# The first two query tiles in two parts of the keys, VO before the FFN weights, and the FFN one slot later

### What is the reference?

```python
def layer(x, Q, K, VO, weight):            # x: 4 x 4096 x 1024, Q and K: 64 x 1024
    n = layernorm(x)
    scores = (n @ Q.T) @ (n @ K.T).T / 32  # rank 64
    x = x + softmax(scores) @ (n @ VO)
    h = layernorm(x)
    w_scale = mean(abs(weight)) + 1e-8
    w_quant = clip(round(weight / w_scale), -1, 1)
    a_scale = max(abs(h), axis=-1) + 1e-8
    a_quant = round(clip(h / a_scale * 127, -128, 127))
    return x + (a_quant @ w_quant.T) * (w_scale * a_scale / 127)
```

### What was edited?

The keys of query tiles 0 and 1 are taken in two parts, A (keys 0 to 2047) and B (the others). Part A has its own maximum (`negmax_part`), exponentials and transposes (into `PTA`, in the room of `wq`), and its PV result goes to `OA`, scaled by exp of the difference of the two maxima (`factor`, `evict_first`); VectorE adds it to part B's (`combine`). TensorE's order becomes A0, A1, B0, B1, then slots 2 to 15. The first PV matmuls of A0 stand ahead of the last projection. VO is loaded when the last x tile has landed, ahead of the weights, and the weights are issued between the transposes of tiles 0 and 1. The FFN of tile t runs in slot t + 3 instead of t + 2, so one more FFN tile stands behind the last slot. The last x tile is normalised on VectorE, which also evicts two of the transposed tiles. The two constant rows of xkT and xqT are gone. The diff is cut to its core.

```diff
-S_LAG = 7
-S_STEP = {min(4 * j + 7, NT): j for j in range(NG - 1)}
...
-FF_LAST = NQ - 5
-WTOT_POS = 6
...
+NE = 2
...
+S_LOOP = {7: (0, 0), 11: (0, 1), 15: (0, 2), 19: (0, 3), 23: (0, 4), 27: (0, 5), 30: (1, 0), 31: (1, 1)}
...
+S_AT = {("A", 0, 6): (1, 4), ("A", 0, 7): (1, 5), ("A", 1, 0): (1, 6), ("A", 1, 1): (1, 7)}
+S_AT.update({("A", 1, 2 + p): (2, p) for p in range(4)})
+S_AT.update({("A", 1, 7): (2, 4), ("B", 0, 0): (2, 5), ("B", 0, 1): (2, 6), ("B", 0, 2): (2, 7)})
+S_AT.update({("B", 1, 1 + 2 * p): (3, p) for p in range(4)})
+S_AT.update({("", 2, p): (3, 4 + p) for p in range(4)})
+S_AT.update({("", 2, 7 + p): (4, p) for p in range(8)})
+S_AT.update({("", 3, 4 + p): (5, p) for p in range(8)})
+S_AT.update({("", t, 1 + p): (t + 2, p) for t in range(4, NQ - 2) for p in range(8)})
+PHASES = [("A", 0), ("A", 1), ("B", 0), ("B", 1)] + [("", t) for t in range(2, NQ)]
...
+V_AT = {("B", 1, 2 + c): (0, c) for c in range(6)}
+V_AT.update({("", 2, c - 6): (0, c) for c in (6, 7)})
+V_AT.update({("", 2, 5 + c): (1, c) for c in range(DC)})
+V_AT.update({("", t, 2 + c): (t - 1, c) for t in range(3, NQ) for c in range(DC)})
+FF_LAST = NQ - 6
+F_AT = {("", t + 3, 8 + j): (t, j) for t in range(FF_LAST + 1) for j in range(DC)}
+WTOT_AT = ("", 2, 3)
...
+def o_bank(kind, t, h):
+    return {("A", 0): 2, ("A", 1): 0, ("B", 0): 4, ("B", 1): 2}.get((kind, t), 0) + h
...
-        KQT = P[:, 0:DC * 128]
+        KQT = wq[:, 0:DC * 128]
+        OA = [wq[:, 5120:7168].bitcast(F32), wq[:, 1024:3072].bitcast(F32)]
+        PTA = [wq[:, 1024 + 2048 * t:1024 + 2048 * (t + 1)] for t in range(NE)]
...
-            for q in range(4):
-                turn_p(0, q)
+            turn_p(0, 0)
+            turn_p(0, 1)
+            turn_p(1, 0)
+            turn_p(1, 1)
+            turn_p(0, 2)
+            turn_p(0, 3)
+            for j in (2, 3, 4):
+                weight(j)
+            turn_p(1, 2)
+            turn_p(1, 3)
+            for j in (5, 6, 7, 0, 1):
+                weight(j)
             load(0)
             load(1)
             turn_o(0, 0)
-            for q in range(4):
-                turn_p(1, q)
-            for t in range(1, NQ):
+            turn_p(2, 0)
+            turn_p(2, 1)
+            turn_o(0, 1)
+            turn_p(2, 2)
+            turn_p(2, 3)
+            turn_o(1, 0)
...
+            for i in range(NT - 1):
+                if i == NT - 4:
+                    e.wait_ge(d_x[(NT - 1) % NX], 16 * ((NT - 1) // NX + 1))
+                    e.dma_start(out=VOc[:].rearrange("p (c f) -> p c f", f=1024),
+                                in_=vo.rearrange("(c p) f -> p c f", p=128)).then_inc(d_vo, 16)
                 e.wait_ge(d_x[i % NX], 16 * (i // NX + 1))
                 e.wait_ge(v_nmr, i // 2 + 1)
                 e.tensor_scalar(out=xn[:, 1024 * i:1024 * (i + 1)], in0=xs[i % NX], scalar1=rstd[:, i:i + 1],
                                 scalar2=nmr[:, i:i + 1], op0=OP.mult, op1=OP.add).then_inc(g_xn, 1)
-            e.wait_ge(d_P[3], 16)
-            e.dma_start(out=VOc[:].rearrange("p (c f) -> p c f", f=1024),
-                        in_=vo.rearrange("(c p) f -> p c f", p=128)).then_inc(d_vo, 16)
...
+            def negmax_part(t):
+                e.wait_ge(v_s, S_POS[t, 3] + 1)
+                e.tensor_reduce(out=nma[:, t:t + 1], in_=pmax[:, NG * t:NG * t + 4], axis=AX, op=OP.max,
+                                negate=True).then_inc(v_nma, 1)
...
+            def normalise_last():
+                i = NT - 1
+                e.wait_ge(v_nmr, NT // 2)
+                e.tensor_scalar(out=xn[:, 1024 * i:1024 * (i + 1)], in0=xs[i % NX], scalar1=rstd[:, i:i + 1],
+                                scalar2=nmr[:, i:i + 1], op0=OP.mult, op1=OP.add).then_inc(v_xn, 1)
...
+            normalise_last()
+            keep_scores(0, 5)
+            evict_xT(NT - 3)
+            keep_scores(1, 0)
+            evict_xT(NT - 1)
+            keep_scores(1, 1)
+            keep_scores(0, 6)
+            keep_scores(1, 2)
+            keep_scores(1, 3)
+            negmax_part(1)
+            keep_scores(0, 7)
             negmax(0)
+            for j in range(4, NG):
+                keep_scores(1, j)
+            negmax(1)
+            for j in range(NG):
+                keep_scores(2, j)
+            negmax(2)
+
+            def combine(t, h):
+                e.wait_ge(t_pv, 2 * t + h + 1)
+                e.wait_ge(a_oa, 2 * t + h + 1)
+                if t:
+                    e.wait_ge(d_O[h], 16 * t)
+                e.tensor_tensor(out=O[:, 512 * h:512 * h + 512], in0=pb[o_bank("B", t, h)][:],
+                                in1=OA[t][:, 512 * h:512 * h + 512], op=OP.add).then_inc(v_o, 1)
...
+            combine(0, 0)
+            weight_abs(2)
+            weight_abs(3)
+            combine(0, 1)
+            weight_abs(4)
+            keep_scores(3, 0)
+            weight_abs(5)
+            keep_scores(3, 1)
+            combine(1, 0)
+            weight_abs(6)
+            keep_scores(3, 2)
+            weight_abs(7)
+            keep_scores(3, 3)
+            combine(1, 1)
+            weight_abs(0)
+            keep_scores(3, 4)
+            weight_abs(1)
+            for j in range(5, NG):
+                keep_scores(3, j)
+            negmax(3)
             settle()
             e.reduce_sum(out=wst[:, 0:1], in_=asum8[:], axis=AX).then_inc(v_wsum, 1)
-            for j in range(4):
-                keep_scores(1, j)
             weight_scale()
-            for j in range(4, NG):
-                keep_scores(1, j)
-            negmax(1)
-            for j in range(NG):
-                keep_scores(2, j)
-            negmax(2)
-            for t in range(1, NQ):
-                if 0 <= t - 3 <= FF_LAST:
-                    out_rows(t - 3)
+            row_inv(0)
+            chain(0)
+            for t in range(2, NQ):
+                if 0 <= t - 4 <= FF_LAST:
+                    out_rows(t - 4)
...
+                if i >= 2 and i - 2 != NT - 3:
                     evict_xT(i - 2)
+                if i in (24, 26):
+                    exps(0, (i - 24) // 2)
                 if i >= 7 and i % 4 == 3:
                     evict_kq(i // 4 - 1)
             evict_xT(NT - 2)
-            evict_xT(NT - 1)
+            exps(1, 0)
+            exps(1, 1)
             evict_kq(NG - 1)
...
+            def factor(t):
+                e.wait_ge(v_nm, t + 1)
+                e.activation(out=alpha[:, t:t + 1], in_=nma[:, t:t + 1], func=AF.Exp, scale=-1.0,
+                             bias=nm[:, t:t + 1]).then_inc(a_alpha, 1)
+
+            def evict_first(t):
+                e.wait_ge(a_alpha, t + 1)
+                for h in range(2):
+                    e.wait_ge(t_pva, 2 * t + h + 1)
+                    e.activation(out=OA[t][:, 512 * h:512 * h + 512], in_=pb[o_bank("A", t, h)][:], func=AF.Copy,
+                                 scale=alpha[:, t:t + 1]).then_inc(a_oa, 1)
+
+            factor(0)
+            exps(0, 2)
+            exps(0, 3)
+            evict_first(0)
+            factor(1)
+            exps(1, 2)
+            exps(1, 3)
+            evict_first(1)
...
                 if i >= 5 and i % 4 == 1:
                     project(i // 4 - 1)
-                if i in S_STEP:
-                    scores(0, S_STEP[i])
+                if i in S_LOOP:
+                    scores(*S_LOOP[i])
+            pv("A", 0, 0)
+            scores(0, 6)
             project(NG - 1)
-            if NT in S_STEP:
-                scores(0, S_STEP[NT])
-            scores(0, NG - 1)
-            for j in range(4):
-                scores(1, j)
-            for t in range(NQ):
-                for pos in range(16):
-                    if (t, pos) in S_AT:
-                        scores(*S_AT[t, pos])
-                    if t >= 1 and 0 <= pos - VO_POS < DC:
-                        proj_out(t - 1, pos - VO_POS)
-                    if 0 <= t - 2 <= FF_LAST and 0 <= pos - FF_POS < DC:
-                        ffn(t - 2, pos - FF_POS)
-                    if (t, pos) == (0, WTOT_POS):
+            scores(1, 2)
+            scores(1, 3)
+            pv("A", 0, 1)
+            scores(0, 7)
+            for kind, t in PHASES:
+                for pos in range(2 if (kind, t) == ("A", 0) else 0, 16 if kind == "" else 8):
+                    at = (kind, t, pos)
+                    if at in S_AT:
+                        scores(*S_AT[at])
+                    if at in V_AT:
+                        proj_out(*V_AT[at])
+                    if at in F_AT:
+                        ffn(*F_AT[at])
+                    if at == WTOT_AT:
                         e.wait_ge(v_wsum, 1)
-                        e.matmul(pb[2][:, 0:1], onesf[:], wst[:, 0:1], start=True, stop=True).then_inc(t_wtot, 1)
-                    for kb in range(4):
-                        pv(t, pos // 8, 4 * (pos % 8) + kb)
+                        e.wait_ge(v_o, 4)
```

(231 more changed lines are left out.)

61 lines of the change are left out of this document (24 added, 37 removed).

### What does the profiler show before the change?

The page is one execution under the profiler, slowest core; times in us unless marked ns, Lnnn a source line. Parts: engine busy times, 40 slices in busy tenths (PEclk is TensorE's granted clock), DMA queues, the critical chain, the costliest instruction groups (busy, mean ns, idle before and its releaser), DMA issues.

```text
span 465.5 us, 7070 instructions; the slowest of 8 cores (462.2 to 465.5 us)
## 1 busy us (share of the span) xinstructions
PE 410.6 (88%) x1994; PEld 189.7 (41%) x1994; DVE 280.6 (60%) x667; ACT 154.4 (33%) x279; POOL 63.0 (14%) x60
## 2 busy tenths in 40 slices
PE   0277775876979999999999999999999999999985
PEld 0244442332434444444444444444444444444432
DVE  2778953851575656666566657574847574723564
ACT  0378884161664140404040404040404041300110
POOL 5566770185000000000000000000000000000000
PEclk9998899797989999999999999999999999999998
DMA  8999992997538293947465564637382829385123
GB/s 203 320 337 330 302 291 53 185 165 122 101 24 159 55 171 68 161 79 148 86 141 105 122 120 107 129 99 130 99 136 92 149 81 134 101 198 97 23 68 136
DMA packets 112565, 65.47 MB, mean 141 GB/s; under 512 B 102032, under 2 KB 102032, under 8 KB 112528
## 3 DMA queue, kind: packets, MB, share of 16 engines
q1 hardware_dynamic: 111344, 62.67, 59.3%
q0 software_dynamic: 1184, 2.36, 3.5%
HBM read 34.08 MB, written 8.39 MB: 91 GB/s over the span
## 4 chain that ended last, share of the span: by engine, by line
PE 79%; DMA 6%; issue 5%; ACT 5%; DVE 4%; SPq 0%; DVEq 0%; ACTq 0%
PE pb L574 46%; PE pb L599 12%; PE pb L619 10%; PE pb L566 5%; PE pb L556 3%; DMA PT<-P 3%; DMA W<-xb 3%; ACT PT L455 2%; PE pb L547 2%; PE pb L630 1%; ACT lnv L445 1%; ACT xkT L460 1%; DVE S L289 1%; DVE mv L276 0%; SPq L154 0%
## 5 line engine op out<-in xcount | busy, mean ns | idle before, releaser
L574 PE MATMUL pb<-xn,PT 128*128 128x512 bf16 x1024 | 261.4, 384 | 11.0 <-DMA PT<-P 11.0
L574 PEld LDWEIGHTS pb<-xn,PT 128*128 128x128 bf16 x1024 | 100.7, 99 | 135.8 <-issue 17.8
L289 DVE TENSOR_SCALAR_CACHE_REDUCE S<-pb 128x512 f32<-128x512 f32 x128 | 87.9, 691 | 101.8 <-PE pb L566 100.1
L491 ACT CAST O<-pb 128x512 bf16<-128x512 f32 x32 | 18.7, 585 | 215.9 <-PE pb L574 215.9
L484 ACT ACTIVATE P<-S,nm 128x1024 bf16<-128x1024 f32 x64 | 72.7, 1136 | 24.9 <-DVE nm L294 24.9
L599 PE MATMUL pb<-VOc,OT 128*128 128x512 bf16 x256 | 75.6, 381 | 0.0
L566 PE MATMUL pb<-xkT,xqT 66*128 66x512 bf16 x128 | 49.0, 386 | 6.0 <-DVE S L289 2.8
L547 PE MATMUL pb<-ident,xn 128*128 128x128 bf16 x256 | 22.3, 244 | 29.4 <-POOL xn L244 16.8
L270 DVE BATCH_NORM_STATS2 st<-W 128x6 f32<-128x512 f32 x52 | 33.8, 664 | 9.8 <-DMA W<-xb 9.4
L599 PEld LDWEIGHTS pb<-VOc,OT 128*128 128x128 bf16 x256 | 25.3, 99 | 31.0 <-issue 1.1
L619 PE MATMUL pb<-wq,aqT 128*128 128x512 bf16 x128 | 35.8, 379 | 0.0
(11 more groups left out here) (61 smaller groups left out, 230.2 us busy)
## 6 DMA issues: line engine op xcount, KB each, us to landing
W<-xb SPq DMA_DIRECT2D x36, 512.0 KB, 7.2
hx<-xb SPq DMA_DIRECT2D x12, 512.0 KB, 6.4
y<-W SPq DMA_DIRECT2D x9, 512.0 KB, 7.1
W<-wt SPq DMA_DIRECT2D x8, 512.0 KB, 5.8
y<-hx SPq DMA_DIRECT2D x6, 512.0 KB, 6.0
VOc<-vo POOLq DMA_DIRECT2D x1, 2048.0 KB, 19.5
PT<-P SPq DMA_TRANSPOSE x64, 3.3
OT<-O SPq DMA_TRANSPOSE x32, 3.1
```

Of the source, the lines that this page charges most:

```text
L289: e.tensor_scalar(out=S[:, 512 * j:512 * j + 512], in0=pb[s_bank(s)][:], scalar1=1.0, scalar2=None, op0=OP.mult, op1=OP.max, accum_out=pma ...
L574: last = e.matmul(pb[h][:], PT[t % 2][:, 128 * kb:128 * kb + 128], xn[:, 1024 * kb + 512 * h:1024 * kb + 512 * h + 512], start=(kb == 0), ...
```

### What were the times without the change?

| | before |
|---|---|
| median of 3 runs (lowest, highest) | 471.76 us (467.04, 490.32) |
| time of the profiled execution, and its span on the slowest core | 467.09 us, 465.5 us |
| TensorE busy (PE) | 410.6 us, 88% |
| VectorE busy (DVE) | 280.6 us, 60% |
| ScalarE busy (ACT) | 154.4 us, 33% |
| GpSimd busy (POOL) | 63.0 us, 14% |
| mean granted TensorE clock, 8 cores | 0.966 to 0.971 |

### What was expected?

TensorE was taken as the bound from about 84 us. Removed at most 11.0 + 2.4 + 6 + 2.3 = 21.7 us, less 7 given back, leaves 14.7: 467 - 14.7 is about 452 us, 8 chances in 10 for 443 to 460.

### Did it help?

The kernel now needs 6.4% more time.

The kernel after takes 498.68 us (median of 4 runs, 498.61 to 501.43) where the kernel before took 470.61 us (4 runs, 467.04 to 490.32). The ratio is 1.0638, with a 95% interval of 1.0557 to 1.0718: slower by about 30 us. The forecast was 452 us.

The account below looks back on a forecast made before the run.

Parts of the forecast that it names:

- TensorE's matmuls are as many as before: Whole kernel, TensorE: the forecast counted the same number of matmuls after the change and put no cost on them.
- the waits that fall away: TensorE between load phase and steady state, and in the tail: waits of 11.0, 2.4 and 2.3 us removed at most.
- The waits for the transposed exponentials of tiles 0 and 1: TensorE after the load phase: 11.0 us together, to go because PV can start on half of the keys.
- the last aq: Tail: TensorE's 2.3 us wait for aq, to be covered by the extra FFN tile.
- The wait for score banks: TensorE between load phase and steady state: 2.4 us on the chain that sets the end, to fall away.
- what is given back: Losses set against the gain, 7 us: two stalls of 2 us, 2 us at lower clock, 1 us from slower transposes.
- The two stalls foreseen in slot 2: Slot 2, 2 us each: the weight total waits for tile 3's scores, then VectorE runs tile 0's chain before tile 4's.
- 1 us for transposes slowed by the VO load: Transposes running beside the VO load get slower, costing 1 us.
- 6 us of low clock removed, 2 us added: Lower-clock stretches after TensorE's early waits: 6 us removed with the waits, 2 us added behind the two new stalls.
- The path to 463 us: Strongest way to the other side: loads ahead of tile 2's transposes land them some 10 us late, waits only move.

### Why was the prediction wrong?

The forecast was 452 us, a gain of 15 us over 467; measured were 498.7 us, a loss of about 30.

- **The main cause: score matmuls of 64 rows instead of 66.** The change dropped the two constant rows of xkT and xqT. With 64 rows in the kernel before, and nothing else changed, it took 488.83 us against 466.76: 22.1 us more. With 66 rows put back in the kernel after, it took about 479.8 us against 498.7: 18.9 us less, or 17 if each is set against the kernel before that ran beside it. Either way it is the larger part of the loss. Each lone score among matmuls of 128 rows costs 0.2 us more (a step of a score, two VO and four PV matmuls takes 1.72 us instead of 1.52), and there are 128 of them. With 64 rows in the kernel before and its scores in pairs from slot 2 on, so that this price is paid half as often there, it took 476.29 us instead of 488.83. The Trainium skill, in "TensorEngine Tiling (Array Packing)", Key Properties, says that changing the tiling mode drains TensorE, and its Available Configurations list modes of 64 and of 128 rows. The runs agree if 64 rows run in such a mode and 66 in the full one, with 0.1 us lost at each change. That the hardware takes the mode from the number of rows is my reading; no other count than 64 and 66 was tried.
- **The step that failed first: "TensorE's matmuls are as many as before".** The count is true, 1994 both times, but the forecast took it for the cost. The removed rows were in sight in the diff, and got no term in the sum. It should have been a loss of 17 to 22 us.
- **Part right: the waits that fall away.** The waits for the transposed exponentials of tiles 0 and 1 (11.0 us) and for the last aq (2.3 us) are gone; in the tail the extra FFN tile covers aq as forecast. The wait for score banks, 2.4 us and forecast to go, grew to 8.3.
- **The second step that failed: what is given back, put at 7 us.** Between 80 and 205 us TensorE waits 20.8 us, where the kernel before waited 13.4; with 66 rows put back it is 25.3 us. The two stalls foreseen in slot 2, of 2 us each, are there: 1.5 us for the weight total, and 4.4 us for tile 4's scores behind the chain of tile 0. Not foreseen were 4.9 us for the last keys (7.2 with 66 rows) and 3.5 us (6.7 with 66 rows) for the transposed O. The eviction of the last keys on ScalarE stood behind an exponential that waited for a transpose of 16.2 us beside the VO load, where the median one took 3.2. The forecast allowed 1 us for transposes slowed by the VO load.
- **The third step that failed: 6 us of low clock removed, 2 us added.** From 80 to 205 us the mean granted clock was 0.89 where it had been 0.93. By the trace, TensorE's matmuls there took some 10 us longer than the same ones at full clock, against some 6 us before (an estimate). The four slow stretches follow the waits of 4.9, 3.5, 4.4 and 2.6 us; before there were three such waits. No run separates the clock from the waits.
- **The path to 463 us, named as the strongest way to the other side, was right in kind and not in place.** It had VO, the weights and two x tiles delay the transposes of tile 2's exponentials. No wait for these shows. The transposes of the first parts and of O were late instead. With 66 rows the new order cost 13 us instead of winning 15. Three runs on top of that looked for the share of each. Evicting the last keys earlier left 476.75 to 479.4 us, as it only moved a wait of 7.2 us to one of 4.5. With the two x tiles moved behind the transposes of O as well, it took 472.12 to 475.76 us, 4 us less, which shows that share. With VO loaded later instead, it took 485.99 us. Some 7 us over the kernel before are left. By the trace of the kernel with 66 rows, the early keys and the later x tiles, 5.3 us of them are waits between 80 and 205 us (18.7 us against 13.4), the largest for score banks (8.4 us) and for the transposes of the first parts (3.8 us); against them stand the 2.3 us saved in the tail. No run takes these waits away, so this part is argued, not shown, and the remainder stays open.

### What carries over to other kernels?

Compare the forms of the operands before and after, not only the counts: a contraction of 64 rows between matmuls of 128 cost 0.2 us each time, which two padding rows removed. If such matmuls can't be padded, put them side by side: the second of a pair cost 0.22 us, as one of 66 rows does. And when a wait is split to start work earlier, list which loads stand ahead of or beside the transfers that release it, and try their order: two x tiles ahead of a transpose cost 4 us here, and a 2 MB load cost 8 us more in one place than in another.

### What did the runs show that was not expected?

- The cost of a 64-row matmul is nowhere in its own duration, 0.39 us against 0.38, but in the starts around it. The idle time in front of the weight loads shows it at once: 0.42 us each, against 0.12 us with 66 rows.
- In the kernel after, two VectorE instructions of tile 0's chain take twice their usual time. The timeline of VectorE after, at tile 0 and at a later tile:

```profile
144.82 1.46 DVE L475 TENSOR_SCALAR hn<-hn,tst 128x1024 f32<-128x1024 f32 x1
146.39 1.33 DVE L480 TENSOR_SCALAR aq<-hn 128x1024 bf16<-128x1024 f32 x1
...
195.48 0.76 DVE L475 TENSOR_SCALAR hn<-hn,tst 128x1024 f32<-128x1024 f32 x1 [0.46 <-DVE tst L471]
196.41 0.69 DVE L480 TENSOR_SCALAR aq<-hn 128x1024 bf16<-128x1024 f32 x1 [0.17 <-DVE hn L475]
```

  From 137 to 157 us GpSimd scales the FFN weights; at 195 us it is idle. In the kernel before it was done with them ahead of tile 0's chain, whose same two instructions took 0.75 and 0.69 us. So the change put that chain beside this work, which puts 1.3 us more ahead of the scores that TensorE waits for. The Trainium skill, in "GPSIMD Engine Reference", Key points, names contention between the two engines for the SBUF interface when VectorE runs in a two-port mode. The trace agrees in direction, but no run separates it. Not every overlap costs VectorE time: an instruction of the same form that started at 141.59 us, ahead of GpSimd's at 141.88, kept its 0.75 us, and GpSimd's took 1.45 us where its others took 1.1.
